# Softmax attention in 128x32 array tiles, loops written out, steps reordered by groups of heads

**Profiler page.** One profiled execution on the slowest core, in us unless ns is written; L12 is line 12 of the kernel. 1 busy time (PEld: TensorE's weight loads), 2 busy tenths in 40 slices (PEclk: granted clock), 3 DMA queues, 4 the chain that ended last, 5 costly groups with the idle time before them and its releaser, 6 DMA issues.

```text
span 1547.5 us, 23126 instructions
## 1 busy us (share of the span) xinstructions
PE 1338.1 (86%) x7912; PEld 598.3 (39%) x7912; DVE 1055.9 (68%) x2271; ACT 705.7 (46%) x929; POOL 203.9 (13%) x243
## 2 busy tenths in 40 slices
PE   5975789989868679588999999999999999999977
PEld 3442378654325545262222322222222323223153
DVE  6442462573325768697888978887888888888065
ACT  2211102232110123544666666666666666667932
POOL 0420002015000037431000000000000000000012
PEclk9998999989978889698999999999999999999988
DMA  9499617033996002991422443134422443230011
GB/s 308 123 298 250 156 40 230 1 113 117 286 246 197 26 2 82 237 142 57 71 39 50 79 80 48 49 63 79 80 34 48 78 80 50 51 60 1 1 55 55
DMA packets 71450, 157.09 MB, mean 102 GB/s; under 512 B 14655, under 2 KB 51617, under 8 KB 64929
## 3 DMA queue, kind: packets, MB, share of 16 engines
q1 hardware_dynamic: 69802, 150.36, 41.3%
q0 software_dynamic: 1536, 5.24, 1.2%
HBM read 137.52 MB, written 17.84 MB: 100 GB/s over the span
## 4 chain that ended last, share of the span: by engine, by line
PE 64%; DVE 13%; DMA 13%; issue 5%; ACT 2%; POOL 1%; SPq 1%; DVEq 0%; ACTq 0%
PE psum L1396 15%; PE psum L1340 14%; PE psum L1384 13%; DMA area<-in_expert_out 11%; DVE area L1593 4%; PE psum L548 4%; PE psum L432 3%; PE psum L1008 2%; PE psum L826 2%; PE psum L492 1%; DVE xn L202 1%; PE psum L514 1%; PE psum L448 1%; PE psum L418 1%; PE psum L837 1%
## 5 line engine op out<-in xcount | busy, mean ns | idle before, releaser
L1593 DVE TENSOR_REDUCE area<-psum 128x1 f32<-128x512 f32 x1024 | 646.7, 685 | 113.9 <-PE psum L1340 104.5
L1522 ACT ACTIVATE area<-psum 128x1024 f32<-128x1024 f32 x512 | 500.6, 1023 | 242.3 <-PE psum L1384 242.1
L1340 PE MATMUL psum<-area 96*128 96x512 bf16 x1024 | 364.4, 392 | 39.3 <-DVE area L1593 27.3
L1384 PE MATMUL psum<-area 99*128 99x512 bf16 x1024 | 308.3, 384 | 14.5 <-issue 8.2
L1396 PE MATMUL psum<-area 128*32 128x512 f32 x2048 | 272.7, 605 | 1.0 <-ACT area L1522 1.0
L1340 PEld LDWEIGHTS psum<-area 96*128 96x128 bf16 x1024 | 99.4, 98 | 342.8 <-DVE area L1593 247.7
L1384 PEld LDWEIGHTS psum<-area 99*128 99x128 bf16 x1024 | 96.5, 99 | 128.6 <-issue 30.9
L1709 POOL TENSOR_TENSOR area<-area 128x16 f32<-128x16 f32 x16 | 3.6, 224 | 744.1 <-DVE area L1617 744.1
L492 PE MATMUL psum<-area 128*32 128x352 f32 x512 | 52.9, 537 | 53.0 <-DMA area<-in_expert_out 49.2
L585 ACT ACTIVATE area<-psum 128x176 f32<-128x176 f32 x32 | 10.2, 318 | 191.0 <-PE psum L492 191.0
L250 ACT COPY xnT<-psum 128x512 f32<-128x512 f32 x48 | 27.6, 587 | 131.8 <-PE psum L261 131.7
(11 more groups left out here) (227 smaller groups left out, 1375.0 us busy)
## 6 DMA issues: line engine op xcount, KB each, us to landing
area<-in_expert_in SPq DMA_DIRECT2D x32, 1408.0 KB, 15.3
area<-k_parts SPq DMA_DIRECT2D x96, 256.0 KB, 9.6
area<-v_ones SPq DMA_DIRECT2D x16, 1024.0 KB, 14.8
area<-in_expert_out SPq DMA_DIRECT2D x32, 384.0 KB, 16.8
area<-in_expert_out SPq DMA_DIRECT2D x32, 320.0 KB, 20.2
area<-q_parts SPq DMA_DIRECT2D x96, 64.0 KB, 2.3
dispatch_table<-xn SPq DMA_DIRECT2D x2, 2048.0 KB, 8.6
area<-in_L_ffn_switch_w SPq DMA_DIRECT2D x16, 256.0 KB, 4.3
```

Source lines behind the costliest of these rows:

```text
L1340: nc.tensor.matmul(bank[5 + (b + j) % 3], QS[b][0:STACK, h, qt * P:(qt + 1) * P], KS[b][0:STACK, h, kc * BLOCK:(kc + 1) * BLOCK], start=Tr ...
L1384: ins = nc.tensor.matmul(bank[h], KS[b][0:STACK_M, h, kt * P:(kt + 1) * P], QS[b][0:STACK_M, h, :], start=True, stop=True)
L1522: nc.scalar.activation(PT[kt % 2][:, 2 * pair:2 * pair + 2, :], psum[:, 2 * pair * 512:(2 * pair + 2) * 512].rearrange("p (h n) -> p h n", ...
L1593: nc.vector.tensor_reduce(mx[:, j // 4, j % 4:j % 4 + 1], bank[5 + (r + j) % 3], AX_X, ALU.max).then_inc(s["mxd"], 1)
```

**Old kernel.**

| | before |
|---|---|
| time, median of 3 (lowest to highest) | 1543.3 us (1538.21 to 1547.92) |
| profiled execution, its own time | 1549.87 us |
| its span | 1547.5 us |
| mean granted TensorE clock | 0.944 |
| TensorE busy | 1338.1 us (86%), 7912 matmuls |
| VectorE busy | 1055.9 us (68%) |
| ScalarE busy | 705.7 us (46%) |
| chain that ended last, largest shares | PE 64%, DVE 13%, DMA 13%, issue 5% |
| bytes moved by DMA | 157.09 MB |

**Reference program.**

```python
q, k, v = (split_heads(q), split_heads(k), split_heads(v))      # 16 heads of 16
scores = jnp.einsum('bhqd,bhkd->bhqk', q, k) * scale            # 2048 x 2048 per head
attn = jnp.einsum('bhqk,bhkd->bhqd', jax.nn.softmax(scores, axis=-1), v)
g = jax.nn.sigmoid(gate)
combined = g * mem_out + (1.0 - g) * attn
```

**Patch.** All score matmuls are cut into four of 32 output partitions each, so that they use the same 128x32 shape of the array as the weighted sums. The weighted sums run two tiles of keys behind the scores, over the border of a step, with four buffers of exponentials in place of two. Steps go through the query blocks inside a group of heads, so a group's keys are loaded once, into two buffers; the values are read from the table in SBUF where they were made, without the trip through DRAM. The split of the negated maximum into three parts moves from VectorE to GpSimd. All loops over steps are written out. The diff, cut to its core (`combine` is the body of the old loop on GpSimd, `denominators` and `rows` keep their work):

```diff
-        KS = [... for _ in range(3)]
+        KS = [... for _ in range(2)]
-        VS = [c(TILES * HPG * VW).rearrange("p (t n) -> p t n", t=TILES) for _ in range(3)]
-        PT = [c(HPG * BLOCK).rearrange("p (h n) -> p h n", h=HPG) for _ in range(2)]
+        va = c(TILES * HEADS * VW).rearrange("p (t h n) -> p t h n", t=TILES, h=HEADS)
+        PT = [qk[i // 2].rearrange("p c n -> p (c n)")[:, i % 2 * HPG * BLOCK:(i % 2 + 1) * HPG * BLOCK]
+              .rearrange("p (h n) -> p h n", h=HPG) for i in range(4)]
...
+            def load_queries(st):
+                b, g, col = st % 3, st // BLOCKS, st % BLOCKS * BLOCK
...
+            def load_keys(g):
+                for i, part in enumerate(K_PARTS):
+                    src = k_dram[part, g * HPG * HD:(g + 1) * HPG * HD, :].rearrange("(h r) n -> r h n", r=HD)
+                    e.dma_start(KS[g % 2][HD * i:HD * (i + 1)], src).then_inc(s_k[g % 2], 16)
...
-            for g in range(HGROUPS):
-                e.dma_start(v_dram[:, TILES * g:TILES * (g + 1), :],
-                            va[:, :, HPG * g:HPG * (g + 1), :].rearrange("p t h n -> p t (h n)")).then_inc(s["vd"], 16)
...
-            load_values(0, 0)
-            load(1, 1)
-            load(2, 2)
+            load_queries(1)
+            load_queries(2)
             e.wait_ge(s["mem"], 1)
             e.dma_start(wo, ...)
-            load_values(1, 1)
-            load_values(2, 2)
+            load_keys(1)
             store_max(0, 0)
             for st in range(STEPS - 1):
                 store_max((st + 1) % 3, st + 1)
                 if st + 3 < STEPS:
                     e.wait_ge(s["pv"], (st + 1) * 16)
-                    load(st % 3, st + 3)
-                    load_values(st % 3, st + 3)
+                    load_queries(st + 3)
+                    if st % BLOCKS == BLOCKS - 1 and st // BLOCKS + 2 < HGROUPS:
+                        load_keys(st // BLOCKS + 2)
...
-                nc.tensor.matmul(bank[5 + (b + j) % 3], QS[b][0:STACK, h, qt * P:(qt + 1) * P],
-                                 KS[b][0:STACK, h, kc * BLOCK:(kc + 1) * BLOCK], start=True, stop=True).then_inc(s["mx"], 1)
+                for r in range(0, P, VW):
+                    ins = nc.tensor.matmul(bank[5 + (b + j) % 3][r:r + VW, :], QS[b][0:STACK, h, qt * P + r:qt * P + r + VW],
+                                           KS[keys % 2][0:STACK, h, kc * BLOCK:(kc + 1) * BLOCK], start=True, stop=True)
+                ins.then_inc(s["mx"], 1)
...
+                for kt in range(TILES):
+                    if kt == 12 + EARLY // 4 and st + 1 < STEPS:
                         max_rows((b + 1) % 3, st + 1)
                     for pair in range(2):
+                        e.wait_ge(s["exp"], st * 32 + (2 * kt + pair + 1))
+                        for h in (2 * pair, 2 * pair + 1):
+                            for r in range(0, P, VW):
+                                ins = nc.tensor.matmul(bank[h][r:r + VW, :], KS[g % 2][0:STACK_M, h, kt * P + r:kt * P + r + VW],
                                                        QS[b][0:STACK_M, h, :], start=True, stop=True)
+                        ins.then_inc(s["st"], 1)
+                        maxima(2 - pair)
+                    if kt < 2:
+                        if not first:
+                            weighted_values((st - 1) // BLOCKS, TILES - 2 + kt)
                         maxima(1)
+                    elif kt == 2:
+                        if not first:
+                            rows_of_sums(st - 1)
+                        maxima(1)
+                    elif kt == 3:
+                        maxima(1)
+                        e.wait_ge(s["rawT"], st + 1)
+                        weighted_values(g, 0)
+                        weighted_values(g, 1)
+                    else:
+                        weighted_values(g, kt - 2)
+                        maxima(1)
+
+            def weighted_values(g, kt):
+
+                for h in range(HPG):
+                    ins = nc.tensor.matmul(bank[4][VW * h:VW * (h + 1), :], va[:, kt, HPG * g + h, :],
+                                           PT[kt % 4][:, h, :], start=(kt == 0), stop=(kt == TILES - 1))
+                ins.then_inc(s["pv"], 1)
...
-            with e.Fori(0, 4) as i:
-                turn[0] = i
-                for r in (1, 2, 3):
-                    step(r % 3, i * 3 + r, (i + (1 + r // 3)) * 16)
+            for st in range(STEPS):
+                step(st % 3, st, first=(st == 0))
...
-            def negated(m):
+            def largest(m, r):
                 v.wait_ge(s["mxd"], m * 64 + 64)
-                link(nc.vector.tensor_reduce(m16, mx, AX_X, ALU.max))
...
+                nc.vector.tensor_reduce(m16, mx[r], AX_X, ALU.max).then_inc(s["top"], 1)
...
+            def negated(m):
+                e.wait_ge(s["top"], m + 1)
...
+                nc.gpsimd.tensor_scalar(negm, m16, -1.0, None, ALU.mult)
...
+                nc.gpsimd.tensor_copy(nm3[:, 2, :], mr2).then_inc(s["nm"], 1)
```

More of the change, by code:

```diff
@@ L1129, in _program @@
     k_dram = dram("k_parts", [3, DIM, TOKENS], BF16)
-    v_dram = dram("v_ones", [P, HGROUPS * TILES, HPG * 2 * HD])
     def softmax_attention(tag, s_ready, n_ready, before):
         (ln, ln_base), ln_dve, ln_act, ln_pe, ln_pool = layer_norm(s_ready, n_ready, before)
[L1134 to L1137, removed]
+        s = sems(tag, "w cs wg wo qk v va rm ra split exk part2 part3e part3o kd qd0 qd onesr keyones kexp qexp kf qf kft kfT mem memc memb "
+                      "memo mden comb gex st exp pv raw rt rawT rden used mx mxd top nm nmt nms mrow ot oT pj out")
+        s_q = [sem(f"{tag}_queries{b}") for b in range(3)]
+        s_k = [sem(f"{tag}_keys{b}") for b in range(2)]
         VW = 2 * HD
@@ L1143, in softmax_attention @@
         c = Carve()
-        KS = [c(HPG * TOKENS // 2, BF16).rearrange("p (h n) -> p h n", h=HPG) for _ in range(3)]
+        KS = [c(HPG * TOKENS // 2, BF16).rearrange("p (h n) -> p h n", h=HPG) for _ in range(2)]
+        c.at += HPG * TOKENS // 2
         QS = [c(HPG * BLOCK // 2, BF16).rearrange("p (h n) -> p h n", h=HPG) for _ in range(3)]
-        VS = [c(TILES * HPG * VW).rearrange("p (t n) -> p t n", t=TILES) for _ in range(3)]
-        PT = [c(HPG * BLOCK).rearrange("p (h n) -> p h n", h=HPG) for _ in range(2)]
+        c.at += TILES * HPG * VW
+        va = c(TILES * HEADS * VW).rearrange("p (t h n) -> p t h n", t=TILES, h=HEADS)
         qk = [c(CHUNKS * TOKENS).rearrange("p (c n) -> p c n", c=CHUNKS) for _ in range(2)]
+        PT = [qk[i // 2].rearrange("p c n -> p (c n)")[:, i % 2 * HPG * BLOCK:(i % 2 + 1) * HPG * BLOCK]
+              .rearrange("p (h n) -> p h n", h=HPG) for i in range(4)]
         rope = [c(4 * BLOCK).rearrange("p (u n) -> p u n", u=4) for _ in range(2)]
@@ L1152, in softmax_attention @@
         raw, rawT = rope[0][:, 0, :], rope[1][:, 0, :]
-        mx = c(16 * 4).rearrange("p (i k) -> p i k", i=16)
-        m16, mr, mr2 = c(16), c(16), c(16)
+        mx = [c(16 * 4).rearrange("p (i k) -> p i k", i=16) for _ in range(3)]
+        m16, negm, mr, mr2 = c(16), c(16), c(16), c(16)
         nmx = c(P // 2, BF16)
@@ L1225, in store_parts @@
                                 parts[n][:, :, ch, :]).then_inc(stored, 16)
[L1227 to L1238, removed]
+            def load_queries(st):
+                b, g, col = st % 3, st // BLOCKS, st % BLOCKS * BLOCK
+                for i, part in enumerate(Q_PARTS):
+                    src = q_dram[part, g * HPG * HD:(g + 1) * HPG * HD, col:col + BLOCK].rearrange("(h r) n -> r h n", r=HD)
+                    e.dma_start(QS[b][HD * i:HD * (i + 1)], src).then_inc(s_q[b], 16)
+            def load_keys(g):
+                for i, part in enumerate(K_PARTS):
+                    src = k_dram[part, g * HPG * HD:(g + 1) * HPG * HD, :].rearrange("(h r) n -> r h n", r=HD)
+                    e.dma_start(KS[g % 2][HD * i:HD * (i + 1)], src).then_inc(s_k[g % 2], 16)
             def store_max(b, st):
@@ L1332, in max_scores @@
                 h, qt, kc = j // 16, j // 4 % 4, j % 4
+                keys = m // BLOCKS
                 if j == 0:
-                    e.wait_ge(s_ld[b], 192 * (m // 3 + 1) if isinstance(m, int) else turn_of(b))
-                if j == EARLY and not (isinstance(m, int) and m == 0):
+                    e.wait_ge(s_q[b], 96 * (m // 3 + 1))
+                    e.wait_ge(s_k[keys % 2], 96 * (keys // 2 + 1))
+                if j == EARLY and m > 0:
                     e.wait_ge(s["nms"], m)
-                elif not (isinstance(m, int) and m == 0 and j < 3):
+                elif m > 0 or j >= 3:
                     e.wait_ge(s["mxd"], m * 64 + (j - 2))
-                nc.tensor.matmul(bank[5 + (b + j) % 3], QS[b][0:STACK, h, qt * P:(qt + 1) * P],
-                                 KS[b][0:STACK, h, kc * BLOCK:(kc + 1) * BLOCK], start=True, stop=True).then_inc(s["mx"], 1)
+                for r in range(0, P, VW):
```

(110 more changed lines are left out.)

15 lines of the change are left out of this document (6 added, 9 removed).

**Forecast.** TensorE was taken to set the steps, VectorE close behind. A new step, 16 x 2.56 = 41.0 us plus 0.7 and 0.2 for transposes and 1.6 of waits, is 43.5 us; gain 16 x 4.1 = 66, giving 1477 us, 8 in 10 between 1440 and 1550.

**Outcome.** New time over old: 0.967, so faster.

The changed kernel takes 1497.8 us (median of 4, 1482.27 to 1509.11) against 1543.2 us; the ratio is 0.967, 95% interval 0.959 to 0.976. The profiled execution is the longest of the four, 1509.11 us, and is left out of the ratio; the four differ in mean granted clock, 0.913 to 0.927.

A forecast was written before the change was run, and what follows sets the result against it.

The forecast's parts named there:

- The two changes of shape per tile of keys: Softmax steps: TensorE's switches between whole-array and 128x32 matmuls cost 0.27 us of 2.83 per tile of keys, and go.
- Four 128x32 matmuls in the time of one: Scores in the steps: fourfold matmuls and weight loads need one pair every 53 ns; small tiles could run at 50 ns.
- The feared 70 ns: Strongest contrary case: a pair takes 70 ns, a tile of keys 3.2 us, kernel about 1625 us; slower by over 1%: 0.20.
- The border of a step: A step lasted 2.3 us more than sixteen tiles; carried weighted sums and moved negations should hide about half.
- the lighter loads: Keys loaded once per group: the DMA traffic removed sets the end only before the first step; nothing counted.
- The prediction's check on the instruction rate: Score matmuls in the steps: 53 ns needed per pair, against 12.9 us / 256 = 50 ns in a stretch of small array tiles.
- the few transposes: Inside a step, the only work not 128x32 after the change; 0.7 us a step, from 11.0 us in 16 steps.

**Why the prediction was right, and what it missed.**

The forecast of 1477 us, range 1440 to 1550, faster by over 1%, held: 1497.8 us. The way and the mechanism in the steps were right; that the number came so near is partly luck. The forecast gain was 66 us and the measured one 45. In the profiled executions the steps gained 87 us, 21 more than forecast, and the start, by which the stretch from the first max score to the first score is meant, lost 36 us that were not in the sum. Another 11 us were lost ahead of it, in layers that the change doesn't touch; they are not explained. That leaves 40 us between these two executions, of which the one after was the longest of its kernel.

**Main cause of the gain.** TensorE's matmuls in the attention steps nearly all have one array shape, and few data loads run beside them, so that the fourfold stream of score instructions arrives in time. A step went from 47.8 to 42.4 us, 87 us in sixteen steps. With whole-array scores put back everywhere in the new kernel a step took 45.5 us; with tiles alone in the old kernel 48.5 us and the whole kernel was 2.6% slower; with tiles in the old kernel and the loads cut to a fraction 44.9 us. What took back 36 us is the start, 65.3 to 100.9 us, and with whole-array max scores in the start alone the kernel took 1463.5 us.

**The two changes of shape per tile of keys were priced at 0.27 us.** Right, with the size a little high: 2.83 us became 2.59, and it was 2.83 again with whole-array scores in the new order. The 0.24 us sit at the two places where the shape changed, 0.10 us ahead of the burst of weighted sums and 0.14 us behind it. The Trainium skill (TensorEngine Tiling (Array Packing), Tiling Modes) says a change of mode drains the engine and gives no price; this trace agrees, with 0.24 us for two.

**Four 128x32 matmuls in the time of one.** Held: eight groups and a burst of weighted sums fill 2.59 us, about 0.216 us per group of four score matmuls or 54 ns per pair of weight load and matmul. The feared 70 ns did not come as a rate (it would have made a tile of keys 32 x 0.070 + 0.85 = 3.1 us, a little less than the 3.2 of the prediction). Slowness from many instructions came in another way, as stalls of up to 5 us when their fetch was held up.

**The border of a step was mis-sized.** The prediction said that carrying the weighted sums over the border and moving the negations would hide about half of 2.3 us, but its sum then left 43.5 - 41.0 = 2.5 us for transposes and waits. A step took 42.4 us, 16 x 2.59 = 41.4 and 1.0 more; these 1.5 us a step are 24 us of gain that the sum lacked. With whole-array scores in the new order only 0.2 us were left (45.5 - 16 x 2.83), so of the 16 x 0.24 = 3.8 us that one shape saves, 2.8 reached a step. What hid the border is not separated: the order, the negations, the loads and the loops changed together, and no run took them apart. The written-out loops, for which the prediction had no term, may be a good part. The old kernel stood still three times for 2.6 to 3.0 us where its loop goes back, 8.2 us, and ran at 1.2 GHz for 13.7 us behind these waits; in the new order with whole-array scores both are gone. By these rows (8.2 us, and up to half of 13.7) that is an estimated 8 to 15 of the 37 us that the steps gained there without tiles.

**A step that failed: the lighter loads were counted for nothing, except before the first step.** Their share of the gain can't be had from the kernel before, where TensorE's waits on issue (for nothing that the profile shows) came to 8.2 us between 760 and 1380 us and none had loads beside it, but the tiles need it. In the old kernel with tiles these waits were 45.6 us, and none but three of some 3 us were left when the loads were cut. In the new kernel, with whole-array max scores in the start, 2 MB more per step, read by nobody, raised a step from 42.7 to 46.6 us. The packets show the cause: while loads filled the DMA engines, TensorE's instructions came 13 to 19 us apart in place of 8.8, and TensorE went on 1.3 to 1.6 us after each late packet had landed. The Trainium skill (Runtime: NRT & Kernel Launch, Instruction fetch mechanics) says that instructions come in blocks of 16 KiB by a DMA queue, and that this is mostly hidden. The packets of 16384 bytes agree; hidden it was only while the DMA engines had room. The prediction's check on the instruction rate looked at TensorE alone, not at what feeds it.

**A second step that failed: the start was not in the sum.** The prediction said that the few transposes would be the only whole-array work left, which is true in the steps. In the start 48 of the 80 groups of max scores stand between whole-array transposes and matmuls; before the change all had one shape, afterwards each group brings two changes. The diff showed it, since the function for the max scores is called in both places. At 2.4 GHz a mixed group takes 0.99 us against 0.69, 48 x 0.30 = 14 us by this estimate. The larger part is the clock: it was 1.2 GHz from 650.0 to 759.2 us, with TensorE busy for 87.86 of the 93 us from 660 on, and a group took 1.75 us. With extra matmuls ahead, in the waits, it stayed at 2.4 GHz; with whole-array scores it rose by itself, at 661 us. How long it stays low with mixed shapes differs from kernel to kernel: in the old kernel with tiles it rose at 708 us, in the one with light loads too only at 741 us, and their starts were 88.5 and 100.9 us. What decides the moment is not settled by these runs; the clocks of the four executions after, 0.913 to 0.927, and their times, 1509 to 1482 us, fit it, but only one of them has a trace.

**What to carry to other kernels.**

Matmuls of one array shape are worth most where every neighbour has that shape: before changing a helper's shape, list all its callers and look at what stands between the calls. Smaller array tiles multiply instructions, and instructions share the DMA engines with data; if the data loads come in bursts that fill the engines, lighten them first or the gain is lost. A profile whose idle time is put down to issue in the middle of a run of like instructions asks for a look at the DMA share and the instruction queue in the same microseconds.

**What the runs showed of the hardware.**

- While loads of 2.5 MB a step held the DMA share at 1.01 to 1.08, the 16 KB packets of TensorE's instructions started 13 to 19 us apart (median 8.8 us from 760 to 1380 us). TensorE, which uses a packet's 256 instructions in about 8.3 us there, stood still 11 times for 1.5 to 5.2 us and went on 1.3 to 1.6 us after the late packet had landed.
- In that kernel nine of fourteen waits over 1 us were followed by 3.4 to 6.9 us at 1.2 GHz, so that a held-up instruction stream cost more than the waits themselves.
- TensorE was busy 87.86 of 93 us at a granted 1.2 GHz, alternating between shapes; a busy share near full on the page does not say that the clock is full too.
- Two changes between whole-array and 128x32 matmuls cost 0.24 us per tile of keys at 2.4 GHz, 0.10 us into the 128x32 shape and 0.14 us out of it.
